# Layers 1 and 2 attention as one stream of eight sequences, with layer 2's norms, projections and routing inside it

### Which function is being tuned?

```python
# layer 1
xn = layernorm(x)                                   # x: (4, 1024, 128)
q, k, v = heads(xn @ w_in + b_in)                   # 16 heads of 8
scores = q @ k.T / sqrt(8) + alibi_bias             # causal
s = softmax(scores) @ v; s = s @ w_out + b_out
even, odd = xn[:, 1:17:2], xn[:, 2:17:2]
m1 = outer(even[:, :4], odd[:, :4]); m2 = outer(even[:, 4:], odd[:, 4:])   # per sequence
h = gelu(xn @ W1.T + scale * (xn @ m1.T) + b1)      # hidden 512: the low-rank network
x = x + s * silu(h @ W2.T + scale * (h @ m2.T) + b2)
# layer 2
xn = layernorm(x)
q, k, v = heads(xn @ Wqkv + bqkv); q, k = rope(q), rope(k)
s = softmax(causal(q @ k.T / sqrt(8))) @ v; s = s @ Wproj + bproj
p = softmax(xn @ router_w.T + router_bias)          # 32 experts
best, idx = top_k(p, 4); best = best / best.sum(-1)
x = x + s * silu(sum_k best_k * expert[idx_k](xn) + shared(xn))
# layer 3: linear attention and a mixture of 8 experts, top 1
```

### What was edited?

`attention_layer`, called once for each layer, becomes `attention_layers`, called once with eight sequences: v = 0 to 3 are layer 1's, v = 4 to 7 layer 2's, 32 groups in one ordered list. `layer_norm` and the call of `route` for layer 2 are gone. The norms of layer 2's sequences are events: those of v = 4, 5, 6 during v = 1, 2, 3, that of v = 7 during v = 4. Projections and splits of v = 4 lie in v = 3. Routing is made of events in v = 4: router logits by sequence in a ring slot, softmax, the eight largest by `max` and their indices by `max_index`, counts by two matmuls on half the experts each, and the slots of one choice at a time with the product on GpSimd. Row placement is spread from there to the end of v = 7. The low-rank network of the first sequence moves from ahead of the steps into steps 52 to 94 of v = 0, like the others. Layer 2's groups now have the three rows that carry layer 1's position bias, as zeros. Weights of layer 2 are loaded at step 30. Buffers of the low-rank network are used again by the routing, and the product with the gate is made in place.

```diff
--- before.py
+++ after.py
...
-    def layer_norm(name, q, loads=()):
...
-    def attention_layer(layer, seqs, loads, x_slots=None):
-
-
-
-        alibi = layer == 1
-        n = f"a{layer}_"
-        max_rows = QK_ROWS + (PARTS if alibi else 0)
-        rows = max_rows + PARTS
+    def attention_layers(seqs, first_loads, second_loads, x_slots, experts, shares):
...
-        prelude = (norm_events(0) if alibi else []) + part_events(0)
-        prelude += [("base", 0)] if alibi else []
-        prelude += [("load", G) for G in range(NQ)] + (sum(lora_events(0), []) + [("base_store", 0)] if alibi else [])
-        for b in range(BATCH):
-            base = NG * STEPS * b
-            if b:
-                spread(back_events(b - 1), base + 7, base + 15)
-                if alibi:
-                    spread(lora_events(b), base + 52, base + 94)
-            if b + 1 < BATCH:
-                if alibi:
-                    spread(norm_events(b + 1), base + 2, base + 20)
-                spread(part_events(b + 1), base + 20, base + 52)
+                placed_at.extend((lo + (hi - lo) * k / len(events), e2) for e2 in together)
+
+        def put_at(pos, *events):
+            placed_at.extend((pos, e) for e in events)
+
+        prelude = norm_events(0) + part_events(0) + [("base", 0)] + [("load", G) for G in range(NQ)] + [("base_store", 0)]
+        for v in range(NV):
+            base = NG * STEPS * v
+            if v:
+                spread(back_events(v - 1), base + 7, base + 15)
+            if v < BATCH:
+                spread(lora_events(v), base + 52, base + 94)
+            if v + 1 < BATCH:
+                spread(norm_events(v + 1), base + 2, base + 20)
+            if 0 < v < BATCH:
+                spread(norm_events(BATCH + v - 1), base + 54, base + 72)
+            if v == BATCH:
+                spread(norm_events(2 * BATCH - 1), base + 17, base + 31)
+                spread(part_events(v + 1), base + 32, base + 62)
+            elif v + 1 < NV:
+                spread(part_events(v + 1), base + 20, base + 52)
+        put_at(30, ("second_loads",))
+        at4 = NG * STEPS * BATCH
+        for b, pos in enumerate((18, 22, 26, 34)):
+            put_at(at4 + pos, ("logits", b))
+            put_at(at4 + pos + 1, ("r_exp", b))
+            put_at(at4 + pos + 2, ("r_top", b))
+            put_at(at4 + pos + 3, ("r_taken", b))
+        for half in range(2):
+            put_at(at4 + 42 + 4 * half, ("total", half))
+            put_at(at4 + 50 + 2 * half, ("earlier", half))
+        put_at(at4 + 48, ("r_count",))
+        put_at(at4 + 54, ("r_add",))
+        for k in range(TOPK):
+            put_at(at4 + 55 + 3 * k, ("r_hot", k))
+            put_at(at4 + 57 + 3 * k, ("r_slot", k))
+        put_at(at4 + 68, ("r_tiles",))
+        spread([("place", b, k, t) for b in range(BATCH) for k in range(TOPK) for t in range(NT)],
+               at4 + 70, NG * STEPS * (NV - 1) + 90)
         for G in range(NQ, NGB):
-            placed_at.append((STEPS * (G - 2) + 12, ("load", G)))
-        if x_slots is not None:
-            for b in range(BATCH):
-                base = NG * STEPS * b
-                spread([("place", b, k, t) for k in range(TOPK) for t in range(NT)], base + 2, base + 90)
-        placed_at.sort(key=lambda v: v[0])
+            put_at(STEPS * (G - 2) + 12, ("load", G))
...
+            odd, even = (qa[0][QK_PAD:QK_PAD + 1].rearrange("p h t -> p (h t)").bitcast(F32)[:, i * 8 * D:(i + 1) * 8 * D].rearrange(
+                "p (r d) -> p r d", d=D) for i in range(2))
+            own_sum = qa[1][QK_PAD:QK_PAD + 1].rearrange("p h t -> p (h t)").bitcast(F32)[:, 0:D]
...
+            turned_f = hT[:, 0:2]
+            w2_flat = w2[:].rearrange("p c d -> p (c d)")
+            NE = NT * E2
+            pr, hit = (w2_flat[:, i * NE:(i + 1) * NE].rearrange("p (t e) -> p t e", e=E2) for i in range(2))
+            taken = w1[:].bitcast(BF16).rearrange("p (e t) -> p e t", t=N)
+            before = gate[:].rearrange("p t d -> p (t d)").rearrange("p (e t) -> p e t", t=N)
+            hot = hT[:, 2:4].rearrange("p c t -> p (c t)").rearrange("p (t e) -> p t e", e=E2)
+            eight = count[:].rearrange("p k e -> p (k e)")
+            best8, at8 = eight[:, 0:8 * NT].rearrange("p (t k) -> p t k", k=8), eight[:, 8 * NT:16 * NT].bitcast(U32).rearrange(
+                "p (t k) -> p t k", k=8)
+            r_sum = rden[:].rearrange("p c t h -> p (c t h)")[:, 0:NT]
+            tiles, upto, adjust, ones_e = (count[:, i] for i in range(4))
+            slot_f = idx
...
+                        if kind == "second_loads":
+                            for dst, src in second_loads:
+                                sp.dma_start(dst[:], src).then_inc(w2_loaded, 16)
+                            sp.dma_start(rope[0][:], a["rope_cos"]).then_inc(w2_loaded, 16)
+                            sp.dma_start(rope[1][:], a["rope_sin"]).then_inc(w2_loaded, 16)
...
+                            own_rows = a["alibi"][:, hs] if alibi(v) else a["zero_rows"][0:PARTS]
+                            sp.dma_start(ka[i][QK_ROWS:max_rows], own_rows).then_inc(qk_loaded[i], 16)
...
+                            pool.tensor_tensor(seqs[v].x[:, ts], seqs[v].x[:, ts], gate[:, ts], ALU.add).then_inc(updated, 1)
+                        elif kind == "r_hot":
+                            k = e[1]
+                            pool.wait_ge(counted, 1)
+                            pool.wait_ge(hot_s, 2 * k + 1)
+                            pool.tensor_tensor(hot, hot, before.rearrange("p e t -> p t e"), ALU.mult).then_inc(hot_s, 1)
...
+                        elif kind == "logits":
+                            b = e[1]
+                            slot = ring(e)
+                            if not b:
+                                pe.wait_ge(w2_loaded, 16 * (len(second_loads) + 2))
+                            for half in range(2):
+                                pe.wait_ge(*freed_of(("ln_turn", BATCH + b, half)))
+                            for t in range(NT):
+                                to = slot[:, t * E2:(t + 1) * E2]
+                                pe.matmul(to, tile_cols(seqs[BATCH + b].xT, t), W["l2_router"][:], start=True, stop=False)
+                                ins = pe.matmul(to, ones3[:], B["l2_rbias"], start=False, stop=True)
+                            ins.then_inc(ring_made, 1)
+                        elif kind in ("total", "earlier"):
+                            half = e[1]
+                            slot = ring(e)
+                            pe.wait_ge(taken_s, TOPK * BATCH)
+                            flat = taken[:, half * HE:(half + 1) * HE].rearrange("p e t -> p (e t)")
+                            pe.matmul(slot[:], ones_sq[:] if kind == "total" else W["earlier"][:], flat, start=True, stop=True
+                                      ).then_inc(ring_made, 1)
...
+                        elif kind == "r_exp":
+                            act.wait_ge(*freed_of(("logits", e[1])))
+                            act.activation(pr, pr, ACT.Exp).then_inc(r_exped, 1)
...
+                        elif kind == "out_proj":
+                            _, v, half = e
+                            if alibi(v):
+                                dve.wait_ge(gate_s, v + 1)
+                                here = gate[:, half * NT // 2:(half + 1) * NT // 2].rearrange("p t d -> p (t d)")
+                                dve.tensor_tensor(here, slot[:], here, ALU.mult).then_inc(ring_v, 1)
+                        elif kind == "logits":
                             b = e[1]
-                            dve.wait_ge(rows_loaded, 32 * (b + 1))
-                            dve.tensor_scalar(even[:], even[:], W["l1_scale"][:], None, ALU.mult).then_inc(even_s, 1)
-                        elif kind == "outer":
-                            _, b, which = e
                             if b:
-                                dve.wait_ge(ring_made, ring_at[("down", b - 1, 1)] + 1)
-                            to, base = (w2, "l1_w2") if which else (w1, "l1_w1")
-                            flat = (lambda v: v[:].rearrange("p c d -> p (c d)")) if which else (lambda v: v[:])
-                            dve.tensor_tensor(flat(to), flat(W[base]), slot[:], ALU.add).then_inc(ring_v, 1)
-                        elif kind == "out_proj" and alibi:
-                            _, b, half = e
-                            ts = slice(half * NT // 2, (half + 1) * NT // 2)
-                            dve.wait_ge(gate_s, b + 1)
-                            if at[e]:
-                                dve.wait_ge(updated, at[e])
-                            ins = dve.tensor_tensor(prod[:].rearrange("p t d -> p (t d)"), slot[:], gate[:, ts].rearrange("p t d -> p (t d)"), ALU.mult)
-                            ins.then_inc(ring_v, 1)
+                                dve.wait_ge(topped, b)
```

(137 more changed lines are left out.)

496 lines of the change are left out of this document (220 added, 276 removed).

### Where does the old version spend its time?

One profiled execution on the slowest core, in us unless ns is written; L12 is line 12 of the kernel. 1 busy time (PEld: TensorE's weight loads), 2 busy tenths in 40 slices (PEclk: granted clock), 3 DMA queues, 4 the chain that ended last, 5 costly groups with the idle time before them and its releaser, 6 DMA issues. The chain is left out here.

```text
span 2867.6 us, 44223 instructions
## 1 busy us (share of the span) xinstructions
PE 2232.3 (78%) x15437; PEld 1302.5 (45%) x15454; DVE 1650.8 (58%) x3303; ACT 1246.7 (43%) x1901; POOL 727.9 (25%) x870
## 2 busy tenths in 40 slices
PE   3778878863899989999740389999999788777474
PEld 2555555542344444444340134444443686455274
DVE  6676767631677747567049277777775343553201
ACT  2343434320466656565520046565666343332143
POOL 1435353441010101000000223233322113663432
PEclk8898888876899999999755599999999899896597
DMA  2111100012011101110000302121210895110185
GB/s 62 39 53 53 46 2 2 2 44 85 2 55 40 54 24 32 46 36 20 1 1 3 106 22 77 42 79 40 79 54 27 257 321 185 41 41 22 38 274 182
DMA packets 144303, 185.77 MB, mean 65 GB/s; under 512 B 26970, under 2 KB 118267, under 8 KB 138976
## 3 DMA queue, kind: packets, MB, share of 16 engines
q1 hardware_dynamic: 103295, 137.52, 16.0%
q0 software_dynamic: 13696, 32.02, 3.5%
q10 hardware_dynamic: 27126, 13.75, 1.7%
HBM read 130.46 MB, written 52.21 MB: 64 GB/s over the span
## 5 line engine op out<-in xcount | busy, mean ns | idle before, releaser
L1743 DVE TENSOR_REDUCE a_mpart<-a_mx 128x1 f32<-128x512 f32 (+3 forms) x1216 | 741.2, 655 | 284.4 <-PE a_mx L1497 148.8
L1653 ACT ACTIVATE a_prob<-a_st 128x1024 f32<-128x1024 f32 (+3 forms) x768 | 607.1, 812 | 487.8 <-PE a_st L1533 374.4
L1497 PE MATMUL a_mx<-a_ka,a_qa 96*128 96x512 bf16 (+3 forms) x1536 | 428.8, 339 | 31.6 <-DVE a_mpart L1743 14.4
L1530 PE MATMUL a_st<-a_qa,a_ka 96*128 96x512 bf16 (+3 forms) x1536 | 416.3, 333 | 29.9 <-ACT a_prob L1653 22.8
L1548 PE MATMUL a_acc<-a_prob,a_v_aug 128*9 128x512 f32 (+3 forms) x3072 | 321.1, 494 | 0.0
L1497 PEld LDWEIGHTS a_mx<-a_ka,a_qa 96*128 96x128 bf16 x1536 | 140.7, 99 | 315.6 <-DVE a_mpart L1743 175.4
L1426 POOL DMA_INDIRECT x_rows<-l_xn,l_slots x128 | 125.4, 980 | 400.0 <-ACT a_prob L1653 390.0
L1533 PE MATMUL a_st<-w_mask_t,identb 128*128 128x128 bf16 x1024 | 208.8, 224 | 0.0
L1530 PEld LDWEIGHTS a_st<-a_qa,a_ka 96*128 96x128 bf16 x1536 | 145.7, 99 | 136.5 <-ACT a_prob L1653 38.6
L2084 PE MATMUL t_psu<-t_xsT,t_w 128*128 128x128 f32 x960 | 152.8, 294 | 23.9 <-DMA t_w<-in_l_experts 17.4
L1500 PE MATMUL a_mx<-w_mask_q,identb 128*128 128x128 bf16 x768 | 165.2, 225 | 0.0
(11 more groups left out here) (438 smaller groups left out, 4055.0 us busy)
## 6 DMA issues: line engine op xcount, KB each, us to landing
t_w<-in_l_experts SPq DMA_DIRECT2D x160, 192.0 KB, 4.2
t_w<-in_l_experts SPq DMA_DIRECT2D x40, 514.0 KB, 7.4
a_qa<-q_parts_dram SPq DMA_DIRECT2D x96, 192.0 KB
a_ka<-k_parts_dram SPq DMA_DIRECT2D x96, 192.0 KB
x_rows<-zeros SPq DMA_DIRECT2D x25, 512.0 KB, 3.6
t_xs<-x_rows ACTq DMA_DIRECT2D x40, 256.0 KB, 4.9
y_rows<-t_y POOLq DMA_DIRECT2D x40, 256.0 KB, 5.1
q_parts_dram<-a_parts SPq DMA_DIRECT2D x24, 256.0 KB, 3.0
```

Of the source, the lines that this page charges most:

```text
L1497: ins = pe.matmul(to, qa[G % NQ][:, h0 + k, qi * P:(qi + 1) * P], ka[G % NQ][:, h0 + k, lo:hi], start=not masked_first, stop=k == per - 1 ...
L1530: ins = pe.matmul(to[:, lo:HALF], ka[G % NQ][:, h, j * P:(j + 1) * P], qa[G % NQ][:, h, ch * HALF + lo:(ch + 1) * HALF], start=True, stop= ...
L1653: act.activation(prob[:, v % NP_, 2 * pair:2 * pair + 2, lo:HALF], sring[s % 2][:, :, lo:HALF], ACT.Exp, scale=1.0 if alibi else scale).th ...
L1743: dve.tensor_reduce(mpart[:, G % 2, h0:h0 + per, qi, piece], slot[:, 0:per * width].rearrange("p (k w) -> p k w", k=per), X, ALU.max).then ...
```

### What were the times without the change?

| | |
|---|---|
| Time, median of 3 runs | 2873.87 us (2872.76 to 2879.74) |
| Span of the profiled execution | 2867.6 us |
| PE busy | 2232.3 us (78%) |
| DVE busy | 1650.8 us (58%) |
| ACT busy | 1246.7 us (43%) |
| POOL busy | 727.9 us (25%) |

### What did the forecast say?

Both attentions were taken as bound by TensorE, nearly idle between them. The terms 213 + 46 - 30 - 35 - 45 + 30 = 179 us saved, from 2873.9 us, gave about 2695 us, range 2660 to 2745 us.

### What happened to the run time?

Change in run time: -4.6%.

| | before | after |
|---|---|---|
| Time, median | 2876.8 us (4 runs, 2872.76 to 2881.04) | 2743.14 us (4 runs, 2732.27 to 2752.16) |
| Ratio to before | | 0.9537, 95% interval 0.9509 to 0.9566 |
| Span of the profiled execution | 2867.6 us | 2750.4 us |
| First exponential of layer 1 | 751.9 us | 717.3 us |
| Last exponential of layer 2 | 2220.7 us | 2101.9 us |

The kernel became 134 us faster by the medians; the forecast was 179 us, 2695 us with a range of 2660 to 2745 us. The profiled execution after is the longest of the four, so the two traces show 117 us of gain (2867.6 - 2750.4).

What follows compares the result with a forecast made beforehand.

Steps and rivals of the forecast that it cites:

- the stretch between the two attentions: From layer 1's last update of x to layer 2's first exponential, TensorE nearly idle: 213 us would go.
- filling layer 1's weakly filled end: The last 50 us of layer 1's attention would take up next-sequence work, worth 30 us.
- norms, projections and first maxima at full clock: TensorE work from the gap, about 60 us mostly at clock 0.5, would come back in the stream as about 35 us.
- The routing's price: In the fifth sequence, 65 us of VectorE work within some 80 us would delay maxima: 45 us charged.
- The low-rank network moved into the stream: Between layer 1's last split and first exponential about 46 us would go; the network would cost about 30 us in the stream.

### Why was the prediction right in its direction and its gain too large?

The forecast was 2695 us, a gain of 179 us; measured were 2743 us and a gain of 134 us, at the edge of the range of 2660 to 2745 us. The change made layer 1's and layer 2's attention one stream, and the gain comes from the stretch between them, in which TensorE was nearly idle: 200 us went there, and 71 us came back as the price of the routing.

- **Main cause of the gain: the stretch between the two attentions is gone. Right.** The forecast took 213 us for it, from layer 1's last update of x to layer 2's first exponential. From the first exponential of layer 1's last sequence to the first of layer 2 there were 391.7 us before and are 181.7 us now, 210 us less, and that with layer 2's first projections done inside. With 30 us for filling layer 1's weakly filled end and 35 us against it for norms, projections and first maxima at full clock, the forecast had 208 us; with the additions in layer 1's second and third sequence taken off, 210.0 - 7.1 - 2.9 = 200 us came. With the routing left out of the stream, layer 2's first sequence takes 154.6 us, as long as the 153.9 us it took when it stood alone, so apart from the routing joining the two streams costs nothing that shows there. The Trainium skill, Perfetto Trace Analysis, section Optimization Strategy, says that where the most-contended engine changes over time, interleaving the regimes may help. The trace agrees: a stage in which VectorE was busy 46.4 of 50 us and TensorE 1.5 us was worth taking in between TensorE-bound ones, even at the price below.
- **The routing's price: the step that missed.** The forecast charged 45 us, from 65 us of VectorE work in some 80 us of a sequence where VectorE has little room. The work was sized well (VectorE is busy 179.1 us in that sequence, 116.5 us without the routing, so 63 us), but the price was 70 us: the sequence takes 224.8 us with the routing and 154.6 us without. By replacing it step by step, 45 us are plain VectorE time (50 additions of 1.22 us in the same place: 199.7 us), 12 us are TensorE's router logits (212.0 us), and 13 us are the rest, which no run took apart. The forecast had the first of these at its right size and had no place for the others: what TensorE itself gets to do, and what it loses while it waits.
- **Why VectorE's spare time didn't help more.** The forecast took the price as work less spare time, as if the work could be moved freely. For even pieces that nearly holds: the 50 additions of 1.22 us lie in about half of the sequence, where VectorE has some 20 us to spare (an estimate, from 116.5 of 154.6 us busy), and 61 - 20 = 41 us is near the measured 45 us. For long runs it doesn't. While VectorE marks the choices of one sequence, 6.6 us without a row maximum, the three ring buffers stay full and TensorE stops: 6.12 us at the longest, and in the sequences that follow TensorE is busy 97% of the time, so little can be made up. Two runs show it. Spread over more than twice the steps, the routing cost no less: the two sequences took 386.1 us instead of 370.9 us, with VectorE busy in only 108 of 152 us of the middle. 33 of TensorE's 42 idle us there fell into the marking and the picking of the eight largest. With nothing else done than cutting these two kinds of run, 4.4 to 5.3 and 6.6 to 7.5 us long, into four pieces each, mostly of 0.8 to 1.8 us, the two sequences took 359.6 us, and 9 us of that idle time were left.
- **The clock.** In the middle of the routing the granted clock is 0.70, with TensorE busy 72.6 of 94.8 us; in the next sequence it is 1.00, with TensorE busy 141.5 of 146.1 us. The 0.70 is a mean of stretches at 0.50 (1.2 GHz) and at 1.00 (2.4 GHz). The same matmuls take longer with it: the 193 that feed the row maxima took 359 ns each instead of 334 ns over the whole sequence. Of 42 us more TensorE busy time about 19 us are neither logits nor their bias, most of it this slowing. The Trainium skill, TensorE: Matmul & The Clock Gate, section "A second HAM failure mode: psum-queue depth-cycling", tells of small idle times between matmul groups with which the clock swings between its two levels; this trace agrees. What the clock alone is worth no run took apart: each run changed the waits with it.
- **The low-rank network moved into the stream: right in mechanism, mis-sized.** The first low-rank network was moved from ahead of layer 1's steps into them. The forecast had 46 us won and 30 us paid (its rows give 47 us, 98.8 less 51.6, for the first). The way from the last split to the first exponential went from 98.8 to 55.9 us, 43 us; the first sequence got 42.6 us longer. With this part alone undone the kernel took 2739.8 us instead of 2743.1 us, a difference inside the spread of both. The whole part is worth nothing that can be measured.
- **What adds up.** The traces have 117 us of gain: 200 us for the joined streams and 43 us for the start, less 43 us for the network in the first sequence, 71 us for the routing, 2 us in the later sequences, 8 us in layer 0 that belong to the execution and not to the change (in six other runs with the same layer 0 it ended 3 to 8 us earlier), and 2 us behind the attention. That is 62 us less than forecast: 26 us by the routing term, 16 us by the network, 8 us by the joined stretch, 8 us by layer 0 and 4 us by the rest. The medians, from executions of which the profiled one is the longest, fall short by only 45 us.
- **The range** held by less than 2 us, and by luck: of the four executions, 2732.3 to 2752.2 us, two lie above 2745 us. It was built around a price for the routing of VectorE's own work less its spare time; the price, 70 us, was above the work itself, 63 us.

### What carries over to other kernels?

A stage that leaves the busiest engine idle is worth merging into the stream of that engine. The other engine's work less its spare time, counted over the steps where the work lies, is only the floor of the price (45 us for 61 us of evenly spread work here). Add what the busiest engine itself gets to do (12 us), and what it loses when a shallow ring in order fills during a long run: the real routing, 63 us of work, cost 70 us. Cut foreign work into short pieces before spreading it; here spreading alone lost 15 us on two sequences, and cutting then won 26.5 us. Cutting without spreading remains to be tried. Work moved from ahead of a full stream into it moves its cost with it, and pays only if the stream has room on the engine that binds.

### What did the runs show of the hardware?

- Marking the four choices writes bf16 with the elements far apart. VectorE took 1.27 us for 256 elements a partition in that form, and 0.42 us for the same comparison written in float32 in order. The 16 such instructions are 20.4 us of the routing. Whether the type or the stride makes it was not tried.
- The eight largest of 32 and their indices are cheap: 178 ns for the eight largest, 74 and 184 ns for the two instructions of the index search.
- GpSimd's product of 1024 elements a partition, one operand read transposed, took 2.9 us, four times; VectorE did other work meanwhile and waited 1.2 to 1.3 us for three of them. VectorE had taken 7.13 us for four times as many elements in the kernel before, 1.78 us for as many.
- Removing more than half of TensorE's idle time in the stretch (from 42 to 19 us) hardly raised its granted clock there (0.80 to 0.82), which had been expected to recover.
